# Attention of a macaron block: a loop over four-head groups written out, and the heads reordered by batch

**Profiler page.** How to read it: one execution, slowest core, us unless ns; L and a number is a source line. 1 busy time by engine, 2 the same in 40 slices (tenths; PEclk the granted TensorE clock), 3 DMA queues, 4 the chain that set the end, 5 groups by cost and what they waited for, 6 DMA issues and landing times.

```text
span 937.8 us, 26875 instructions
## 1 busy us (share of the span) xinstructions
PE 768.3 (82%) x8596; PEld 545.4 (58%) x8596; DVE 632.8 (67%) x1594; ACT 525.1 (56%) x1178; POOL 473.7 (51%) x659
## 2 busy tenths in 40 slices
PE   2959999516899979899889798999998529899990
PEld 2638777412355746667557566566575426677770
DVE  5622443266899979799799798899995666133333
ACT  2331222221788868788688687789888333222222
POOL 4046776330455545556465456454656323357763
PEclk9988999856899999999999999899998858999995
DMA  6311111213331313131313122223110010011114
GB/s 204 119 69 47 53 52 50 68 45 67 70 69 37 72 37 69 38 69 37 65 42 70 38 63 45 45 61 69 36 37 2 1 45 1 26 38 52 53 49 143
DMA packets 35669, 52.79 MB, mean 56 GB/s; under 512 B 8460, under 2 KB 16908, under 8 KB 35532
## 3 DMA queue, kind: packets, MB, share of 16 engines
q1 hardware_dynamic: 30540, 40.71, 17.6%
q0 software_dynamic: 4992, 10.23, 3.6%
HBM read 17.33 MB, written 8.26 MB: 27 GB/s over the span
## 4 chain that ended last, share of the span: by engine, by line
PE 51%; DVE 22%; issue 12%; ACT 7%; DMA 3%; POOL 2%; DVEq 1%; SPq 0%; ACTq 0%; POOLq 0%
PE bank L1175 9%; DVE mpart L1003 6%; DVE probs L1012 5%; PE bank L1138 4%; PE bank L1287 3%; PE bank L1276 3%; PE bank L1277 3%; PE bank L1126 3%; PE bank L1327 3%; PE bank L1162 3%; PE bank L1159 3%; DVE ll L964 3%; PE bank L1164 2%; PE bank L1163 2%; ACT probs L721 2%
## 5 line engine op out<-in xcount | busy, mean ns | idle before, releaser
L1003 DVE TENSOR_REDUCE mpart<-bank 128x1 f32<-128x512 f32 (+3 forms) x384 | 207.1, 548 | 44.1 <-PE bank L1291 28.3
L708 ACT ACTIVATE p<-bank 128x512 f32<-128x512 f32 (+3 forms) x384 | 188.9, 492 | 48.4 <-PE bank L1277 43.7
L721 ACT CAST probs<-p 128x512 f16<-128x512 f32 (+3 forms) x384 | 195.5, 509 | 23.3 <-POOL p L574 21.3
L566 POOL TENSOR_TENSOR probs<-p,probs 128x512 f16<-128x512 f32 (+2 forms) x128 | 136.7, 1068 | 126.3 <-ACT probs L721 126.3
L1012 DVE TENSOR_TENSOR probs<-p,probs 128x512 f16<-128x512 f32 (+3 forms) x256 | 180.8, 706 | 16.0 <-ACT probs L721 16.0
L1276 PE MATMUL bank<-qsks 128*128 128x512 f16 (+3 forms) x384 | 128.9, 336 | 26.7 <-issue 19.5
L1358 PE MATMUL bank<-vh,probs 128*128 128x65 f16 x1152 | 147.7, 197 | 0.0
L1359 PE MATMUL bank<-vls,probs 128*128 128x64 f16 x1152 | 147.3, 194 | 0.0
L574 POOL TENSOR_SCALAR_AFFINE_SELECT p<-p 128x128 f32<-128x128 f32 x256 | 97.5, 385 | 98.1 <-ACT p L708 95.0
L1360 PE MATMUL bank<-vh,probs 128*128 128x65 f16 x1152 | 146.9, 195 | 0.0
L1287 PE MATMUL bank<-qsks 128*128 128x512 f16 (+3 forms) x384 | 130.8, 343 | 17.4 <-DVE mpart L1003 13.2
(11 more groups left out here) (191 smaller groups left out, 1780.9 us busy)
## 6 DMA issues: line engine op xcount, KB each, us to landing
qsks<-hh SPq DMA_DIRECT2D x96, 128.0 KB, 2.4
qms<-hh SPq DMA_DIRECT2D x32, 128.0 KB, 2.4
qsks<-ll SPq DMA_DIRECT2D x32, 128.0 KB, 2.3
km<-ll SPq DMA_DIRECT2D x32, 128.0 KB, 2.4
probs<-w1e SPq DMA_DIRECT2D x8, 256.0 KB, 5.2
xs<-acc SPq DMA_DIRECT2D x8, 256.0 KB, 2.4
w<-w2e SPq DMA_DIRECT2D x8, 256.0 KB, 4.6
hpair<-ye SPq DMA_DIRECT2D x4, 512.0 KB, 3.8
```

Source lines behind the costliest of these rows:

```text
L566: nc.gpsimd.tensor_tensor(pl[c % 2][:, POFF[k]:POFF[k] + n], p32[k % NRING][:, 0:n], ph[c % 2][:, POFF[k]:POFF[k] + n], ALU.subtract).then ...
L708: nc.scalar.activation(p32[k % NRING][:, 0:n], S_BANK[k % 2][:, 0:n], ACT.Exp, scale=SCALE).then_inc(exp_done, 1)
L721: nc.scalar.copy(ph[c1 % 2][:, POFF[k1]:POFF[k1] + n], p32[k1 % NRING][:, 0:n]).then_inc(ph_ready, 1)
L1003: nc.vector.tensor_reduce(mpart[:, i, k0 // 512:k0 // 512 + 1], A_BANK[k % 2][:, 0:n], AX.X, ALU.max).then_inc(max_done, 1)
```

**Starting point.**

| what | value |
|---|---|
| time, median of 3 runs | 939.9 us (937.13 to 942.59) |
| the profiled execution's own time | 939.56 us |
| its span | 937.8 us |
| TensorE busy | 768.3 us (82%) |
| VectorE busy | 632.8 us (67%) |
| ScalarE busy | 525.1 us (56%) |
| GpSimd busy | 473.7 us (51%) |
| mean granted TensorE clock | 0.919 |

**Reference program.**

```python
x = x + 0.5 * ffn(layernorm(x), ...)          # x: (2, 1024, 128)
q = jnp.einsum('bsd,hde->bhse', x, Wq)        # x after a layer norm; k and v likewise
scores = jnp.einsum('bhse,bhte->bhst', q, k)
scores = jnp.where(causal, scores / jnp.sqrt(jnp.float32(E)), jnp.float32(-jnp.inf))
attn = jax.nn.softmax(scores, axis=-1)
out = jnp.einsum('bhst,bhte->bhse', attn, v)
heads = out.transpose(0, 2, 1, 3).reshape(B, S, H * E)
y = x + heads @ Wo                            # then a layer norm with gamma and beta
...
x = x + 0.5 * ffn(layernorm(x), ...)
```

**Modification.** The loop goes: every engine's periods -3 to 33 are written out one after another, and semaphore counts and weight columns are constants. Period c becomes head c % 16 of batch c // 16, so that a pair of heads is complete after every second period; the two buffers of a pair, once one per batch, are now used in turn. The slots of the mask, the subtractions and everything else within a period are kept. The statistics of the first batch's output stay ahead of the last period.

```diff
-        hpair = [sb(f"hpair{i}", [P, QT, 2 * E]) for i in range(NB)]
+        hpair = [sb(f"hpair{i}", [P, QT, 2 * E]) for i in range(2)]
...
-        def head_of(it, c):
-            return it * 2 + c // 2 if it is not None else c // 2
-
-        def cnt(per, it, c, plus=0):
-
-            return per * c + plus if it is None else it * (4 * per) + (per * c + plus)
+        def head_of(n):
+            return n % NH
+
+        def batch_of(n):
+            return n // NH
+
+        def cnt(per, n, plus=0):
+            return per * n + plus
...
-        def ends_pair(n, it, c):
-            return live(n, it, c) and n % 4 >= 2
+        def ends_pair(n):
+            return live(n) and n % 2 == 1
...
-        def run_periods(eng, period, before_last=lambda: None):
-
-            for t in range(-3, FIRST):
-                period(None, t)
-            with eng.Fori(0, (LAST + 1 - FIRST) // 4) as it:
-                for c in range(FIRST, FIRST + 4):
-                    period(it, c)
-            for t in range(LAST + 1, NHEADS + 2):
-                if t == NHEADS + 1:
-                    before_last()
-                period(None, t)
+        PERIODS = range(-3, NHEADS + 2)
...
-                wcol = bass.ds(head_of(it, c + 3) * P, P)
-                t0 = ((c + 3) % 2) * S + 512 * g
-                with kept_addresses():
-                    nc.tensor.matmul(J_BANK[:, :], wqk_h[:, wcol], xh[:, t0:t0 + 512], start=True, stop=False)
...
+                wcol = slice(head_of(c + 3) * P, (head_of(c + 3) + 1) * P)
+                t0 = batch_of(c + 3) * S + 512 * g
+                nc.tensor.matmul(J_BANK[:, :], wqk_h[:, wcol], xh[:, t0:t0 + 512], start=True, stop=False)
...
-            run_periods(pe, period)
+            for c in PERIODS:
+                period(c)
```

More of the change, by code:

```diff
@@ L293, in act_tiles, with pairs_to, wait_split @@
             return range(TB * b + 2, TB * (b + 1))
-        def head_of(it, c):
-            return it * 2 + c // 2 if it is not None else c // 2
-        def cnt(per, it, c, plus=0):
-            return per * c + plus if it is None else it * (4 * per) + (per * c + plus)
+        def head_of(n):
[4 more added lines that the diff above has]
+            return per * n + plus
         def wait_count(eng, s, v):
-            if not isinstance(v, int) or v > 0:
+            if v > 0:
                 eng.wait_ge(s, v)
[L307 to L312, removed]
+        def pairs_to(n, per, plus=0):
+            return per * (n // 2) + plus
+        def wait_split(eng, c, k):
             while k < 0:
@@ L316, in wait_split, with live, projects, pair_banks @@
             if k in POOL_LO:
-                wait_count(eng, pool_lo_ready, cnt(len(POOL_LO), it, c, POOL_LO.index(k) + 1))
+                wait_count(eng, pool_lo_ready, cnt(len(POOL_LO), c, POOL_LO.index(k) + 1))
             else:
                 before = len([j for j in range(k) if j not in POOL_LO])
-                wait_count(eng, pl_ready, cnt(NCH - len(POOL_LO), it, c, before + 1))
-        def ends_pair(n, it, c):
-            return live(n, it, c) and n % 4 >= 2
-        def live(n, it, c):
-            return it is not None or 0 <= n < NHEADS
-        EARLY = (-3, -2)
[L330 to L339, removed]
+                wait_count(eng, pl_ready, cnt(NCH - len(POOL_LO), c, before + 1))
+        def live(n):
+            return 0 <= n < NHEADS
+        def ends_pair(n):
+            return live(n) and n % 2 == 1
+        EARLY = (-3, -2)
+        def projects(c):
+            return live(c + 3) and c > EARLY[-1]
+        def pair_banks(c, q):
+            if c == NHEADS + 1:
                 return S_BANK[q], A_BANK[q]
             return V_BANK, V_BANK
-        def run_periods(eng, period, before_last=lambda: None):
-            for t in range(-3, FIRST):
-                period(None, t)
-            with eng.Fori(0, (LAST + 1 - FIRST) // 4) as it:
-                for c in range(FIRST, FIRST + 4):
-                    period(it, c)
-            for t in range(LAST + 1, NHEADS + 2):
-                if t == NHEADS + 1:
-                    before_last()
-                period(None, t)
+        PERIODS = range(-3, NHEADS + 2)
         block = ctx.enter_context(nc.Block())
@@ L416, in _, with period @@
                 load_outputs(0, b)
-            def period(it, c):
-                if live(c + 3, it, c):
+            def period(c):
+                if live(c + 3):
                     b, r = (c + 3) % 4, (c + 3) % 2
-                    wait_count(sp, main_done, cnt(NCH, it, c, 0))
-                    wait_count(sp, stack_in, cnt(16 * 6, it, c, 3 * 16 * 6))
-                    sp.wait_ge(hi_ready, cnt(2, it, c, 8))
+                    wait_count(sp, main_done, cnt(NCH, c, 0))
+                    wait_count(sp, stack_in, cnt(16 * 6, c, 3 * 16 * 6))
+                    sp.wait_ge(hi_ready, cnt(2, c, 8))
                     sp.dma_start(qs[b][0:E, :], hh[r][0:E, :]).then_inc(stack_in, 16)
@@ L429, in period @@
                     sp.dma_start(ks[b][E:P, :], hh[r][E:P, :]).then_inc(stack_in, 16)
-                    sp.wait_ge(lo_ready, cnt(2, it, c, 8))
+                    sp.wait_ge(lo_ready, cnt(2, c, 8))
                     sp.dma_start(qs[b][E:P, :], ll[r][0:E, :]).then_inc(stack_in, 16)
                     sp.dma_start(km[b][0:E, :], ll[r][E:P, :]).then_inc(stack_in, 16)
-                if live(c + 1, it, c):
-                    sp.wait_ge(mrows_ready, cnt(1, it, c, 2))
+                if live(c + 1):
+                    sp.wait_ge(mrows_ready, cnt(1, c, 2))
                     sp.dma_start(qm[(c + 1) % 4][E:E + 2, :].rearrange("r (i q) -> r i q", i=QT),
                                  mrows[:, :]).then_inc(mrow_in, 16)
-            run_periods(sp, period)
+            for c in PERIODS:
+                period(c)
             store_rows(1)
@@ L556, in _, with period @@
                                         ALU.add).then_inc(beta_added, 1)
-            def period(it, c):
-                if live(c, it, c):
+            def period(c):
+                if live(c):
                     for _, split, k in sorted([(k, False, k) for k in DIAG] + [(k + 1, True, k) for k in POOL_LO]):
@@ L575, in period @@
                                                 pattern=[[1, P]], channel_multiplier=-1).then_inc(mask_done, 1)
-                if live(c + 1, it, c):
-                    pool.wait_ge(v32_ready, cnt(1, it, c, 2))
+                if live(c + 1):
+                    pool.wait_ge(v32_ready, cnt(1, c, 2))
                     nc.gpsimd.tensor_tensor(vl[(c + 1) % 4][:, :, :], v32[(c + 1) % 2][:, :, :],
                                             vh[(c + 1) % 4][:, :, 0:E], ALU.subtract).then_inc(vl_ready, 1)
-            run_periods(pool, period)
+            for c in PERIODS:
+                period(c)
             for b in range(NBLK):
@@ L691, in _, with period @@
                 evacuate_post(b)
-            project_hi(None, EARLY[0], 0)
+            project_hi(EARLY[0], 0)
             for b in range(2, NBLK):
                 evacuate_post(b)
-            project_hi(None, EARLY[0], 1)
+            project_hi(EARLY[0], 1)
             for g in range(2):
-                project_hi(None, EARLY[1], g)
-            def period(it, c):
+                project_hi(EARLY[1], g)
+            def period(c):
                 for k in range(NCH):
-                    if k - 1 in PROJ_SLOTS and projects(it, c):
-                        project_hi(it, c, PROJ_SLOTS[k - 1])
-                    if live(c, it, c):
+                    if k - 1 in PROJ_SLOTS and projects(c):
+                        project_hi(c, PROJ_SLOTS[k - 1])
+                    if live(c):
                         j, q0, n = KCH[k]
-                        act.wait_ge(main_done, cnt(NCH, it, c, k + 1))
-                        wait_split(act, it, c, k - NRING)
+                        act.wait_ge(main_done, cnt(NCH, c, k + 1))
+                        wait_split(act, c, k - NRING)
                         nc.scalar.activation(p32[k % NRING][:, 0:n], S_BANK[k % 2][:, 0:n], ACT.Exp,
@@ L718, in period @@
                         if k1 == 0:
-                            wait_count(act, pv_done, cnt(2, it, c, -2))
+                            wait_count(act, pv_done, cnt(2, c, -2))
                         nc.scalar.copy(ph[c1 % 2][:, POFF[k1]:POFF[k1] + n], p32[k1 % NRING][:, 0:n]).then_inc(ph_ready, 1)
-                    if k == MT_SLOT + 1 and live(c + 1, it, c):
-                        act.wait_ge(mT_psum, cnt(1, it, c, 2))
-                        wait_count(act, mrow_in, cnt(16, it, c, 16))
+                    if k == MT_SLOT + 1 and live(c + 1):
+                        act.wait_ge(mT_psum, cnt(1, c, 2))
+                        wait_count(act, mrow_in, cnt(16, c, 16))
@@ L726, in period @@
                         nc.scalar.copy(mrows[:, :], J_BANK[:, :].bitcast(f16)[0:2 * QT, 0:P]).then_inc(mrows_ready, 1)
```

(115 more changed lines are left out.)

88 lines of the change are left out of this document (44 added, 44 removed).

**After the run.** The kernel now needs 3.4% less time.

The changed kernel takes 906.55 us (median of 4 runs, 905.43 to 909.73) against 939.13 us before (4 runs, 937.13 to 942.59). The ratio is 0.9655 with a 95% interval of 0.9616 to 0.9693, a gain of 32.6 us. The forecast was 907 us.

A forecast was written before the change was run, and what follows sets the result against it. The prediction took the attention to be bound by VectorE, with TensorE close behind. From 939.9 us it took 33 us for five loop turns, nothing for order or registers, giving 907 us, between 899 and 915.

The forecast's parts named there:

- the loop's turns: In the attention's loop, TensorE stands still five times, 19.5 us together, for its own instruction stream; removing the turns saves 33 us.
- registers cost nothing within an iteration: In the attention's loop, register arithmetic costs nothing visible, since loop code away from the turn runs as fast as straight code.
- bound by VectorE: In a stretch of the attention without a loop turn, VectorE is busy 62.88 of 64.60 us, TensorE 60.91.
- the size of a turn: In the attention's loop, each of five turns costs 6.9, 6.35 or 5.3 us by three estimates; 33 us taken in all.
- The sum: Over the attention's five loop turns, 33 us saved, taken from 939.9 us, gives 907 us.
- the one by VectorE's instructions: Loop turn in the attention: 131 instructions in 64.6 us against 120 to 121 in 64.5; 5.3 us each, 26.5 in all.
- the ones by matmuls: Loop turn in the attention: at 875 matmuls in 64.6 us, 780 take 57.6; 6.9 us each, 34.5 for five.
- VectorE's two waits: At one loop turn in the attention, VectorE waits 4.80 and 1.55 us for scores; 6.35 us each, 32 in all.
- the end of the attention: Order by batch only spreads output projections evenly, two pairs in four periods as before; no time of its own in the sum.
- The rival: Attention's straight code fetched once per period: 2 us stall in each of 20 periods, 40 us back, 947 us; slower, chance 0.02.

**Why the prediction was right in sum, and which of its terms were not.**

**The main cause: the loop's turns.** The forecast was that the five turns of the loop are what the change saves, because TensorE stands still at each for its own instruction stream and the other engines wait for its scores. That holds. Of the 32.6 us gained, 27.4 come from writing out the periods alone: with the heads left in their old order the written-out kernel took 911.2 us against 938.7 us. The cause sits at TensorE's turn: with TensorE alone looping and every other stream written out the kernel took 938.2 us, as slow as before, and TensorE's five waits for nothing but its own stream were 19.9 us in all. With eight periods in an iteration, so two turns, the kernel took 924.3 us and there were two such waits, 9.0 us. The forecast that registers cost nothing within an iteration holds as well: the last two periods of an iteration took 14.1 and 14.6 us in the loop and written out. Nor does TensorE wait for its own stream where it first enters the loop, with the same registers to compute: six iterations show five waits. And the attention is bound by VectorE, as forecast: in the changed kernel it is busy 98% of two stretches of 64.5 us.

**What a turn consists of.** At the first turn TensorE stood still 4.16 us by its trace. Of the rest the rows of the kernel before show one part, the clock: in the 6 us from 331 us on, when TensorE had started again, its granted clock was 0.72 on average, and at first 128x512 matmuls followed one another every 0.43 us, against 0.22 us in full flow. The two paces are the levels of 1.2 and 2.4 GHz, the 0.72 a mean over both, and what came before the fall was TensorE's standstill. By an estimate from these figures the lower clock costs TensorE 1.7 us (0.28 of 6 us) on top of the 4.16. The two stretches at that turn:

```profile
327.00:331.00 4.00, 0.02 (x1) 0.00 (x0) 0.73 (x4) 0.90 (x3) 2.06 (x3) 1.00 0.06 8
331.00:337.00 6.00, 5.71 (x47) 3.17 (x48) 2.89 (x8) 3.42 (x9) 0.92 (x4) 0.72 0.02 4
```

In them TensorE starts one matmul in 4 us, and 47 in the next 6. At all five turns:

```profile
331.18 0.39 PE L1276 MATMUL bank<-qsks 128*128 128x512 f16 x1 [4.16 <-issue]
395.20 0.39 PE L1276 MATMUL bank<-qsks 128*128 128x512 f16 x1 [3.71 <-issue]
...
457.78 0.59 PE L1276 MATMUL bank<-qsks 128*128 128x512 f16 x1 [3.71 <-issue]
...
521.87 0.39 PE L1276 MATMUL bank<-qsks 128*128 128x512 f16 x1 [4.16 <-issue]
...
585.32 0.60 PE L1276 MATMUL bank<-qsks 128*128 128x512 f16 x1 [3.74 <-issue]
```

**The first step that was off: the size of a turn.** The sum put 33 us on the turns, 6.6 each; they were worth 27.4 us by the times, 5.5 each. By VectorE's combinations of the row maxima, one per head, it is less: from the one ahead of the first turn to the last the kernel before took 376.6 us and the written-out one with the old order 350.4, so 26.2 us, 5.2 each; a further 1.9 us were lost ahead of the first turn, and why is open. Of the three estimates offered, the one by VectorE's instructions (5.3 us a turn) was nearest; the ones by matmuls (6.9) and by VectorE's two waits (6.35) were too high. Two readings led there. The iteration was taken as 64.5 us, the width of the stretches in the profile; the rows above show turns 64.0, 62.6, 64.1 and 63.5 us apart, 63.5 on average. And four written-out periods were put at 57.6 us; from the first combination to the last the changed kernel takes 448.8 us for 31 periods, 57.9 for four. VectorE's two waits, 4.80 and 1.55 us, were read at one turn alone, the first; over the five turns the trace has 4.0 to 4.8 and 1.2 to 1.6 us.

**The second: the end of the attention.** The forecast said that the new order only spreads the output projections evenly, with as many in four periods as before, and its sum gave the order no term. But at the end of the attention the spread is worth time of its own. Before, periods 32 and 33 both had a pair's output projection, and in period 32 it ran after the last exponential, with TensorE, ScalarE and VectorE handing it on one to the other. Spread over every second period, period 32 has none. The stretch between the last combination of the row maxima and the first statistics fell from 34.5 to 28.3 us. The spread alone, in the kernel that still loops, gave 6.5 us (932.6 us, ratio 0.9942, interval 0.9924 to 0.9959) and the same 28.3 us. That the batches follow one another plays no part: with pairs alternating between the batches the written-out kernel took 906.8 us.

**So the sum came out by two errors that cancel**: 5.6 us too many on the turns, and some 5 us missed at the end. That 907 us met 906.6 so closely is luck; that the turns are the main part is not.

**The danger that did not come: fetching straight code.** The rival was that written-out code has to be fetched once per period where a loop holds it. No stall came back: TensorE has no wait for its own stream in the changed kernel's attention. And the loop was not held. The two instruction queues of the kernel before, packets and MB first:

```profile
q8 instruction: 88, 1.44, 0.7%
q14 instruction: 49, 0.40, 0.2%
```

The same two in the changed kernel:

```profile
q8 instruction: 74, 1.21, 0.5%
q14 instruction: 37, 0.30, 0.1%
```

The kernel with the loop moved more, not less, though the code of 17 periods stands in it where the written-out one has 37. With TensorE alone written out only the larger of the two falls to 1.21 MB; with the other four written out only the smaller, to 0.30. The Trainium skill says in "Runtime: NRT & Kernel Launch", section "Instruction fetch mechanics", that fetching ahead is purely sequential and that a taken branch to a target outside what is held stops the engine until it has been fetched. These traces agree as far as they go: 3.7 to 4.5 us of standstill for TensorE at a turn, none within straight code, and more bytes with the loop. That it is the fetch that TensorE waits for at a turn is argued from this, not shown; no run changed the fetch alone.

**What stays open.** With TensorE alone written out the kernel took 920.2 us, so 9 us above the fully written-out one in the same order, while TensorE alone looping cost as much as all five streams looping (938.2 and 938.7 us): the other turns cost time only where TensorE's does not cover them. ScalarE stood still 2.4 to 2.6 us at each turn, once with nothing named that it waited for. That it is ScalarE's own turn, and not that of another of the four loops, was not tried.

**What to carry to other kernels.**

In this kernel a loop on every engine cost at its turn, not in its registers. Look in the waits for an engine that waits for "issue" as often as the loop turns, and price the turn as the time between turns less that of as much work elsewhere, measured between marks of the same instruction and not over stretches of a chosen width. The turns of several engines hid behind the longest, so that writing out only that engine's stream left the next longest: 18.5 of the 27.4 us were gained. And where work of several iterations comes due together, look at the last one: what is covered within the pipeline stands uncovered at its end.

**What the runs showed of the hardware.**

- A loop's turn stopped TensorE for 3.7 to 4.5 us, with nothing else to wait for that the trace shows. The Trainium skill gives 108 ns for a compare-and-branch ("Advanced Engine Details and Errata", section "Control Flow Timing"); the standstill here is over 30 times that, so by that figure the branch itself is not what a turn costs.
- Writing the code out lowered the bytes that the instruction queues moved, from 1.84 to 1.51 MB, with 26,875 and 23,827 instructions executed: about as many bytes for each executed instruction, 68 and 63, looping or not. So this loop, of four periods an iteration, was fetched again each time around.
